# Attention's q, k and v projections: eight block products replaced by seven

**Trace summary.** How to read it: one execution, slowest core, us unless ns; L and a number is a source line. 1 busy time by engine, 2 the same in 40 slices (tenths; PEclk the granted TensorE clock), 3 DMA queues, 4 the chain that set the end, 5 groups by cost and what they waited for, 6 DMA issues and landing times. The chain is left out here.

```text
span 2427.1 us, 33014 instructions
## 1 busy us (share of the span) xinstructions
PE 2332.9 (96%) x12908; PEld 1997.1 (82%) x12908; DVE 954.0 (39%) x1846; ACT 652.8 (27%) x1147; POOL 265.8 (11%) x184
## 2 busy tenths in 40 slices
PE   1999999999999999999999999999999999979999
PEld 1688888888888888888888888888877788868887
DVE  6433333343343343333333333334346333354444
ACT  2222222222222222222222222222228422233332
POOL 5210100100100100100010010010000000041110
PEclk9999999999999999999999999999999999989999
DMA  4410000000000000000000000000003200001100
GB/s 145 127 53 18 27 19 18 25 20 18 21 24 19 18 27 19 18 27 18 19 27 18 19 26 18 18 27 18 1 36 108 87 0 0 0 18 35 35 17 17
DMA packets 23475, 73.13 MB, mean 30 GB/s; under 512 B 3984, under 2 KB 4144, under 8 KB 22336
## 3 DMA queue, kind: packets, MB, share of 16 engines
q1 hardware_dynamic: 22080, 67.15, 8.7%
q0 software_dynamic: 1280, 4.20, 0.6%
HBM read 67.08 MB, written 4.28 MB: 29 GB/s over the span
## 5 line engine op out<-in xcount | busy, mean ns | idle before, releaser
L730 DVE TENSOR_TENSOR resid<-psum,resid 128x512 f32<-128x512 f32 x260 | 179.8, 691 | 554.5 <-PE psum L161 554.5
L724 DVE TENSOR_TENSOR o_lo<-psum,o_hi 128x512 fp32r<-128x512 f32 x130 | 89.9, 691 | 458.8 <-ACT o_hi L692 458.8
L159 PE MATMUL psum<-y_hi,kept 128*128 128x512 f32 x512 | 207.8, 406 | 15.6 <-ACT v_tok L688 7.7
L159 PE MATMUL psum<-y_hi,w_hi 128*128 128x512 f32 x512 | 205.1, 401 | 0.0
L161 PE MATMUL psum<-y_hi,kept 128*128 128x512 f32 x512 | 204.0, 399 | 0.0
L160 PE MATMUL psum<-y_lo,kept 128*128 128x512 f32 x512 | 203.9, 398 | 0.0
L160 PE MATMUL psum<-y_lo,w_hi 128*128 128x512 f32 x512 | 199.9, 390 | 0.0
L161 PE MATMUL psum<-y_hi,w_lo 128*128 128x512 f32 x512 | 199.4, 390 | 0.0
L705 ACT ACTIVATE ex<-sc 128x256 f32<-128x256 f32 x64 | 26.8, 418 | 548.3 <-DVE sc L751 548.3
L676 POOL TENSOR_TENSOR w_lo<-wraw,w_hi 128x1024 fp32r<-128x1024 f32 x32 | 76.5, 2392 | 757.7 <-ACT w_hi L663 757.7
L676 POOL TENSOR_TENSOR kept<-wraw,kept 128x1024 fp32r<-128x1024 f32 x32 | 76.7, 2396 | 750.3 <-ACT kept L663 750.3
(11 more groups left out here) (253 smaller groups left out, 5085.8 us busy)
## 6 DMA issues: line engine op xcount, KB each, us to landing
wraw<-in_attn_w SPq DMA_DIRECT2D x68, 512.0 KB, 4.0
hankel<-kernel_rows SPq DMA_DIRECT2D x32, 256.0 KB, 3.1
work_f<-in_oct_w SPq DMA_DIRECT2D x8, 680.0 KB, 4.0
resid<-in_xT SPq DMA_DIRECT2D x4, 1024.0 KB, 8.7
kept_f<-in_l_w SPq DMA_DIRECT2D x4, 1024.0 KB, 9.1
outT<-wide SPq DMA_DIRECT2D x16, 256.0 KB, 2.2
work_f<-in_oct_w SPq DMA_DIRECT2D x8, 384.0 KB, 3.1
theta<-in_oct_base SPq DMA_DIRECT2D x1, 1020.0 KB, 6.7
```

What stands on the lines that cost most here:

```text
L159: pe.matmul(out, w[0], x[0], start=start, stop=False)
L724: dve.tensor_tensor(o_lo[:, a, :], psum[:, 5 + a, :], o_hi[:, a, :].bitcast(F32), ALU.subtract).then_inc(tail_free, 1)
L730: dve.tensor_tensor(part, psum[:, bank, :], part, ALU.add).then_inc(tail_free, 1)
```

**Old kernel.**

| what | value |
|---|---|
| time, median of 3 (lowest to highest) | 2427.83 us (2427.58 to 2431.43) |
| time of the profiled execution, its span | 2428.92 us, 2427.1 us |
| busy: TensorE, its weight loads | 2332.9 us (96%), 1997.1 us (82%) |
| busy: VectorE, ScalarE, GpSimd | 954.0 us (39%), 652.8 us (27%), 265.8 us (11%) |
| exponentials in attention (one for each step) | 64 |
| attention, read from the windows | from about 130 us to 1,744 us |
| the stage of the octonion network, layer one | from 1,760 us, from about 2,130 us |

**Task.**

```python
h = s4d_convolution(x)                       # long convolution over features, masked
q = einsum('bsd,de->bse', h, wq)             # 32 heads, the 128 columns of each that the scores use
k, v = ...                                   # 32 heads x 128, from wkv
probs = softmax(where(causal, q @ k.T * 192**-0.5, -1e30))
x = x + einsum('bse,ed->bsd', probs @ v, wo)
x = x + octonion_ffn(conditional(x, labelers))
x = x + layer_one_attention(adapters(x)); x = x + expert_ffn(experts(x))
```

**Modification.** The projections use Winograd's form of Strassen's product. A block of work is now four heads and half of the tokens (1,024), so there are 16 blocks; each has six sets of products, one for q and k of each head and two for v. In a set the weight matrix is cut in two by two blocks (feature halves by q and k, or by the two head pairs for v), and the tokens' matrix in two by two (feature halves by token tiles). Seven products of half the depth (six matmuls of 512 columns, or twelve of 256 for v) replace eight. Their sums over blocks are fp32 additions:

- sums of the weights on GpSimd, then a high part by ScalarE and a low part by GpSimd for each of the seven combinations (in a block, for GpSimd: 44 operations of 256 columns, 11 of 512 for v, 2 of 1,024 for the output weights);
- combinations of the tokens once for each half, on VectorE, 1,024 elements for each partition;
- sums of the products: ScalarE keeps P1 and P5, VectorE adds five products from PSUM, GpSimd makes two additions of 512 columns. The products use banks 0 to 2 in turn.

The convolution writes its masked result undivided, half into the space of the values and half in place of the input, which is loaded again at the middle. Scores now take one head and 1,024 tokens at a time. In layer one, VectorE's copies of the later weights become ScalarE's casts inside the first tile. The convolution's splitting, the loads and the placement of the kept weights follow.

```diff
--- before.py
+++ after.py
...
-                    dve.tensor_tensor(ymask[:, k % 2, :].rearrange("p (s n) -> p s n", s=PB),
...
+                    at = bass.ds(it * (PB * NCB) + k * PB, PB)
+                    y = psum[:, k, :].rearrange("p (s c b) -> p s c b", s=PB, c=KC)
+                    for half, (dst, sem_done) in enumerate(((y0[:, :, :, at], y_first),
+                                                            (u_all[:, :, HALFB:, at], bank_free))):
+                        b = slice(half * HALFB, (half + 1) * HALFB)
+                        dve.tensor_tensor(dst.rearrange("p c b s -> p s c b"), y[:, :, :, b],
+                                          mask[:, :, b].unsqueeze(1).broadcast_to([P, PB, KC, HALFB]),
+                                          ALU.mult).then_inc(sem_done, 1)
...
+PROD = {"P1": 0, "P6": 1, "P5": 2, "P2": 3, "P7": 4, "P4": 5, "P3": 6}
...
+def product_bank(s, j):
+    return (s * 7 + (-3, 0, 1, 2, 3, 5, 6)[j]) % 3
...
+    def high(self, act, it, kind, js, fresh=False):
...
+            if j in SUM_OF:
+                act.wait_ge(self.sum_done, w * 4 + (SUM_OF[j] + 1))
+            act.activation(self.part(kind, j, 0), src, ACT.Copy).then_inc(self.hi_done, 1)
+    def sums(self, pool, it, kind, ks, fresh=False):
...
+                    pool.wait_ge(self.raw_in[p], n)
+                if not fresh:
+                    pool.wait_ge(self.prod_done, product_count(gp, 6 if kind == "V" else 2))
+                pool.tensor_tensor(s1, a21, a22, ALU.add).then_inc(self.sum_done, 1)
+            elif k == 1:
+                pool.wait_ge(self.sum_done, w * 4 + 1)
+                pool.tensor_tensor(s2, s1, a11, ALU.subtract).then_inc(self.sum_done, 1)
+            elif k == 2:
+                pool.wait_ge(self.sum_done, w * 4 + 2)
+                pool.tensor_tensor(s4, a12, s2, ALU.subtract).then_inc(self.sum_done, 1)
+            else:
+                if not fresh and kind != "V":
+                    pool.wait_ge(self.prod_done, product_count(gp, 4))
+                pool.tensor_tensor(s3, a11, a21, ALU.subtract).then_inc(self.sum_done, 1)
+    def low(self, pool, it, kind, js):
+        w = self.order(it, kind)
+        a11, a12, a21, a22 = self.blocks(kind)
+        for j in js:
+            src = {0: a11, 3: a12, 5: a22}[j] if j in (0, 3, 5) else self.part(kind, j, 1, True)
+            pool.wait_ge(self.hi_done, w * 7 + (j + 1))
+            if j == 1:
+                pool.wait_ge(self.sum_done, w * 4 + 3)
+            pool.tensor_tensor(self.part(kind, j, 1), src, self.part(kind, j, 0).bitcast(F32),
+                               ALU.subtract).then_inc(self.lo_done, 1)
+    def first_low(self, pool, it, kind, fresh=False):
+        self.low(pool, it, kind, (0,))
+        self.sums(pool, it, kind, (0, 1, 2), fresh)
+        self.low(pool, it, kind, (1, 2, 3))
+        self.sums(pool, it, kind, (3,), fresh)
+    def last_low(self, pool, it, kind):
+        self.low(pool, it, kind, (4, 5, 6))
...
+        qk = sb(ctx, "qk", [P, 2, HALFTOK])
...
+        yc_raw, yc = overlaid(ctx, "yc", [P, 7, 2, 2, TT])
...
+        def quads(engine, body):
+            body(0, 0, first=True)
+            with engine.Fori(1, QUADS - 1) as it:
+                body(it, 0)
+            body(QUADS - 1, 0, turn=True)
+            body(QUADS, 1, turned=True)
+            with engine.Fori(QUADS + 1, 2 * QUADS - 1) as it:
+                body(it, 1)
+            body(2 * QUADS - 1, 1, last=True)
...
+        def destination(s, g_half, tile):
+            if s in (2, 3):
+                return v_tok[:, g_half, tile, (s - 2) * 2:(s - 1) * 2, :].rearrange("p s n -> p (s n)")
+            return qk[:, g_half, tile * TT:(tile + 1) * TT]
...
+            def mix(it, s):
+                g = it * SETS + s
+                pool.wait_ge(p5_done, g + 1)
+                pool.wait_ge(mix_done, mix_count(g, 2))
+                pool.tensor_tensor(destination(s, 1, 1), u3[:], p5, ALU.add).then_inc(c22_done, 1)
+                pool.tensor_tensor(u2[:], u2[:], p5, ALU.add).then_inc(c22_done, 1)
...
+            def body(it, pair, first=False, turn=False, turned=False, last=False):
+                hw.first_low(pool, it, "H1")
+                mix(it, 0)
+                hw.last_low(pool, it, "H1")
+                if not first:
+                    out_low(it * 2)
+                hw.first_low(pool, it, "V", fresh=first)
+                mix(it, 1)
+                hw.last_low(pool, it, "V")
+                hw.first_low(pool, it, "H2")
...
+            def keep_p1(it, s):
+                g = it * SETS + s
+                act.wait_ge(prod_done, product_count(g, 0))
+                act.wait_ge(mix_done, g * 5 + 2)
+                act.activation(p1, psum[:, product_bank(s, 0), :], ACT.Copy).then_inc(p1_done, 1)
+            def keep_p5(it, s, first=False):
+                g = it * SETS + s
+                act.wait_ge(prod_done, product_count(g, 2))
+                if not (first and s == 0):
+                    act.wait_ge(c22_done, g * 2)
+                act.activation(p5, psum[:, product_bank(s, 2), :], ACT.Copy).then_inc(p5_done, 1)
...
+            def combine(pair, k):
+                b11, b12 = y_block(pair, 0, 0), y_block(pair, 0, 1)
+                b21, b22 = y_block(pair, 1, 0), y_block(pair, 1, 1)
+                t2, t1, t3, t4 = (yc_raw[:, j, 1, :, :] for j in (1, 2, 4, 5))
+                out, a, b, op = ((t1, b12, b11, ALU.subtract), (t2, b22, t1, ALU.subtract), (t3, b22, b12, ALU.subtract),
+                                 (t4, b21, b11, ALU.subtract), (t4, t4, b22, ALU.subtract), (t4, t4, b12, ALU.add))[k]
+                if k in (1, 4, 5):
+                    dve.wait_ge(y_sum, pair * 6 + k)
+                if pair and k < 4:
+                    dve.wait_ge(prod_done, product_count(QUADS * SETS - 1, (2, 1, 4, 5)[k]))
+                dve.tensor_tensor(out, a, b, op).then_inc(y_sum, 1)
+            def combination_low(pair, j):
+                if j in (0, 3, 6):
+                    src = y_block(pair, *{0: (0, 0), 3: (1, 0), 6: (1, 1)}[j])
+                else:
+                    src = yc_raw[:, j, 1, :, :]
+                dve.wait_ge(y_hi, pair * 7 + j + 1)
+                if j == 2:
+                    dve.wait_ge(y_sum, pair * 6 + 2)
+                dve.tensor_tensor(yc[:, j, 1, :, :], src, yc[:, j, 0, :, :].bitcast(F32), ALU.subtract).then_inc(y_ready, 1)
+            def mix(it, s, k):
+                g = it * SETS + s
+                j = (1, 3, 4, 5, 6)[k]
+                dve.wait_ge(prod_done, product_count(g, j))
+                out, other = ((u2[:], p1), (destination(s, 0, 0), p1), (u3[:], u2[:]),
+                              (destination(s, 1, 0), u3[:]), (destination(s, 0, 1), u2[:]))[k]
+                if k == 0:
+                    dve.wait_ge(p1_done, g + 1)
+                    dve.wait_ge(mix_done, g * 5 + 5)
+                if k in (2, 3):
+                    dve.wait_ge(mix_done, mix_count(g, 0 if k == 2 else 2))
+                if k == 4:
+                    dve.wait_ge(c22_done, g * 2 + 2)
+                dve.tensor_tensor(out, psum[:, product_bank(s, j), :], other, ALU.add).then_inc(mix_done, 1)
...
-            def project(S, e, par, off, tile):
-                bank = proj_bank(S, e)
-                cols = slice(tile * TT, (tile + 1) * TT)
-                for c in range(KC):
-                    mm = mm3(pe, bank, weight(par, off + c * GH * DH), (y_hi[:, c, cols], y_lo[:, c, cols]),
-                             c == 0, c == KC - 1)
-                mm.then_inc(proj_done, 1)
...
-            def values(S, e, par, tile, half):
...
+            def product(it, s, name, fresh=None, start=False):
+                j = PROD[name]
+                bank = product_bank(s, j)
+                g = it * SETS + s
+                kind = ("H0", "H1", "V", "V", "H2", "H3")[s]
+                if fresh is not None:
+                    pe.wait_ge(y_ready, fresh * 7 + j + 1)
+                if s != 3:
+                    pe.wait_ge(hw.lo_done, hw.order(it, kind) * 7 + (21 + j + 1))
+                if name == "P6":
+                    pe.wait_ge(p1_done, g + 1)
+                elif name != "P1":
+                    pe.wait_ge(mix_done, {"P5": g * 5 + 4, "P2": g * 5 + 5, "P7": mix_count(g, 0),
+                                          "P4": mix_count(g, 1), "P3": mix_count(g, 2)}[name])
+                elif not start:
+                    pe.wait_ge(p5_done, g)
+                w = hw.part(kind, j, 0), hw.part(kind, j, 1)
+                if kind == "V":
+                    for i in range(2):
+                        at = slice((2 * (s - 2) + i) * P, (2 * (s - 2) + i + 1) * P)
+                        out = psum[:, bank, i * GH * DH:(i + 1) * GH * DH]
+                        for c in range(2):
+                            n = slice(c * GH * DH, (c + 1) * GH * DH)
```

(309 more changed lines are left out.)

429 lines of the change are left out of this document (249 added, 180 removed).

**Outcome.** The edit saved 4.9% of the run time.

| | before | after |
|---|---|---|
| time, median (lowest to highest) | 2428.01 us (2427.58 to 2431.43) | 2309.19 us (2307.52 to 2311.74) |
| span of the profiled execution | 2427.1 us | 2305.7 us |
| busy: TensorE, its weight loads | 2332.9 us, 1997.1 us | 2190.6 us, 1875.2 us |
| busy: VectorE, ScalarE, GpSimd | 954.0, 652.8, 265.8 us | 1287.6, 708.1, 1158.6 us |

The ratio is 0.9509, 95% interval 0.9492 to 0.9525: faster by 119 us.

A forecast was written before the change was run, and what follows sets the result against it. The prediction took TensorE to bound attention, where the change acts. From 2,428 us it took 130 and 10 us and added 22 and 48 us, giving 2,358 us, range 2,300 to 2,425 us.

The forecast's parts named there:

- The main cause: Attention: TensorE sets the time, and saving an eighth of the work for q, k and v removes 130 us.
- The weights by overlapping records: Attention: matmul records, used only as weights, put q, k and v at 33.1 of 51.5, or 64%.
- the length of the stage: Attention: the stage before the change lasts about 1,614 us, 25.2 us for each of 64 steps.
- the stall: Attention: 3 us of stall allowed for each of 16 blocks, adding 48 us.
- Start, turn and end: Attention: token combinations add 8 us at the start and 6 us between the halves, the last softmax 8 us; 22 us.
- Layer one: Ahead of layer one: VectorE's copies go, behind which TensorE waits 13.5 us; about 10 us come back.

**Why the prediction was right in direction and range, and 49 us too high.**

The prediction was 2,358 us (2,300 to 2,425), the measured time 2,309 us, from 2,428 us.

**The main cause held.** The forecast was that TensorE sets the time of attention and that dropping one of eight block products of q, k and v takes 130 us from it. The trace after the change gives the price: matmuls of 512 columns start 0.227 us apart and of 256 columns 0.120 us apart, so 64 sets lose 6 x 0.227 us and 32 sets 12 x 0.120 us, 133 us. With the matmuls of one product issued twice in every set, and nothing else touched, the kernel took 2,421.2 us in place of 2,309.2: the seventh product saved is worth 112 us net, after the waits that it lays bare, out of the 119 us measured. The weights by overlapping records (64% for q, k and v) came near; the length of the stage was misread (1,614 us; from attention's first product to the first of the octonion stage it is 1,687 us), which made the term some 5 us smaller than 64% of the true length gives. The two errors are of opposite sign, and the term of 130 us came within 3 us of the trace.

**The step that failed: the stall.** The forecast allowed 3 us of stall for each of 16 blocks, 48 us. A step before took 25.87 us, a block of four 103.5 us. Less 133 / 16 = 8.3 us that would be 95.2 us; the blocks after are 95.75 us apart. So the net stall is 0.6 us for each block, 9 us in all, and this term of the sum, 39 us too large, holds most of the 49 us. Gross it is one wait of 0.92 us ahead of one of four scores, in all but the first block those of the block's first set, where the last mix waits for GpSimd. VectorE is busy 434 us of 700 and GpSimd 477, but in the other sets GpSimd's addition is in time: in one block read in the trace the last mix of the second and of the fifth set ended 4.7 and 3.5 us ahead of the scores, since products and output matmuls stand between, and in the sixth it ended only 0.2 us ahead, but there VectorE's transposes came last and GpSimd had ended 3.1 us before the mix began. With GpSimd's addition made 1.3 us longer in all 96 sets the kernel lost 50 us, not 125: only the first set in each block was at its edge.

**What a longer stall would have cost.** That same run shows what a stall of this kind can cost once it grows: in most blocks the wait went from 0.92 to 2.35 us, and behind 11 of 14 such waits TensorE ran below its full clock (granted 0.66 in the 5 us around one of them, 1.00 on both sides), which took another 1.6 us each. Behind the other three it kept its clock, so the length of the wait alone does not decide. The change as made stays on the cheap side: behind 14 waits of 0.92 to 1.08 us the next scores always follow after 22.1 us, and around one of them the granted clock reads 1.00.

**Start, turn and end: 22 us forecast, 21 us measured, and that close by luck.** The forecast was 8 us of waits for token combinations at the start, 6 us at the turn between the halves and 8 us for the last softmax. After the change attention holds 16 x 95.75 = 1,532 us of blocks and 52 us besides, before 64 x 25.87 = 1,656 us and 31 us. The turn takes 17 us of the 52: around it the scores that open a block start 103.1 and 105.2 us after those of the block ahead, in place of 95.75 us. Its two longest waits:

```profile
894.48 0.80 PE L159 MATMUL psum<-yc,wh 128*128 128x512 f32 x1 [5.67 <-DVE yc L1000]
907.92 0.77 PE L159 MATMUL psum<-yc,wh 128*128 128x512 f32 x1 [4.49 <-ACT kept_f L885]
```

Start and end together take 35 us in place of some 15, which is 20 us more and not 16. Against this stand 16 us that went away and for which the forecast had no term: in the kernel before, seven steps, one in eight, took 27.7 to 29.7 us in place of 25.87, most of it in waits of TensorE (total us, times, longest us):

```profile
PE psum L159 <- ACT v_tok L688: 7.7, 5, 1.6
PE psum L159 <- issue: 3.8, 2, 1.9
```

So 17 + 20 - 16 = 21 us. In the whole kernel after, the waits for token combinations and for the first products behind them (12.9 and 9.6 us, of which 5.5 us lie ahead of attention's first product) and for the last softmax (8.2 us) make up 25 of the 52 us.

**Layer one: 10 us forecast, 10.0 us measured.** With the copies of the later weights back on VectorE layer one grew by 10.6 us and TensorE's wait of 11.7 us came back; the kernel took 2,322.0 us.

**Not forecast: 6.8 us ahead of attention.** The kernel before split its first weights on GpSimd at the moment when VectorE built the convolution's factors. With four GpSimd operations put back at that place, three VectorE operations of 256 elements went from 0.43 to 2.44 us and more, and TensorE's first work from 34.4 to 40.6 us. The prediction had no term for it.

Together, by the two profiles: -133 (products) + 9 (stall) + 21 (edges) - 10 (layer one) - 7 (ahead of attention) - 1.5 (octonion stage, not the change's: it took 328.2 us in the kernel before and in four later runs, 326.7 us only in this profile) = -121.5 us, against -121.4 us between the spans. The forecast of -70 us was 51 us off by this count: 39 us in the stall, 7 us ahead of attention, 3 us in the products, the rest in small parts.

What stays open: of the 12.8 us with the copies put back, about 2 us are outside layer one. Ahead of layer one the two profiled executions differ by 4.9 us, in stretches that this edit leaves alone and where the granted clock differs (0.80 and 0.90 around the turn), so this part is not shown to come from the copies. Why the clock fell behind 11 of 14 like waits and not behind three is not shown either.

**What to carry to other kernels.**

Where one engine has hardly any gaps, most of the work taken from it comes back (here 112 us net of 133), provided that the engines that now carry the additions have room where each result is needed: read that from the spacing of the products and from when the last addition ends, not from busy shares. A wait of an engine for another costs more than itself where TensorE's clock falls behind it (here 1.6 us behind 11 of 14 waits of about 2.4 us), so the tightest place is worth finding before more work is put on the helpers. And what moves between VectorE and GpSimd should be checked for being there at the same time.

**What the runs showed of the hardware that I had not expected.**

The softmax's subtraction on VectorE in the groups of instructions, before and after (busy us, mean ns, idle before):

```profile
L751 DVE TENSOR_TENSOR sc<-sc,stat 128x256 f32<-128x256 f32 x64 | 27.2, 425 | 2.2
```

```profile
L1038 DVE TENSOR_TENSOR sc<-sc,stat 128x256 f32<-128x256 f32 x64 | 40.7, 637 | 2.2
```

- GpSimd held VectorE up where both read SBUF: VectorE operations with two SBUF inputs took 2.44 to 2.51 us in place of 0.43 us while GpSimd subtractions of 2.5 us each ran. In attention, the softmax's subtraction of 256 elements rose from 425 to 637 ns on average with GpSimd busy two thirds of the time, but VectorE's additions of 512 elements with one input in PSUM stayed at 690 ns. The Trainium skill says that the two share a port pair that one operation holds for its whole length, and that VectorE contends for it with two SBUF inputs ("SBUF — State Buffer", section SBUF: two separate sides); the trace agrees in both.
- Idle times of 2.34 to 2.51 us of TensorE between dense products were followed by a lower granted clock in 11 of 14 cases (0.66 over 5 us at one of them, 1.00 at one of the other three); 14 idle times of 0.92 to 1.08 us were not (1.00 at one of them). In the kernel before, one of the seven waits of 1.5 to 1.9 us at every eighth step was (0.83 from 1,590 to 1,600 us).
